# Skipped context columns summed in two halves over 22 trips, and setup work moved out of the space between two passes

**Profiler page.** How to read it: one execution, slowest core, us unless ns; L and a number is a source line. 1 busy time by engine, 2 the same in 40 slices (tenths; PEclk the granted TensorE clock), 3 DMA queues, 4 the chain that set the end, 5 groups by cost and what they waited for, 6 DMA issues and landing times.

```text
span 777.6 us, 23202 instructions
## 1 busy us (share of the span) xinstructions
PE 578.6 (74%) x7465; PEld 422.6 (54%) x7466; DVE 446.1 (57%) x1377; ACT 249.6 (32%) x619; POOL 268.2 (34%) x320
## 2 busy tenths in 40 slices
PE   1588877888479999999775949939849824787870
PEld 1276666777123333333664937838838724676760
DVE  4656666888855551111679588487497452343334
ACT  1555552222134444444023234124124102232320
POOL 5134434456534444443001204304404331333330
PEclk9778999999699999999996969759759656999995
DMA  4198886567257762222000000000000025787865
GB/s 107 22 262 244 245 268 122 133 128 176 53 164 222 228 193 63 62 61 52 1 1 1 5 1 3 28 4 3 30 0 4 30 57 155 239 254 220 267 194 162
DMA packets 86866, 86.74 MB, mean 112 GB/s; under 512 B 11520, under 2 KB 66816, under 8 KB 86800
## 3 DMA queue, kind: packets, MB, share of 16 engines
q1 hardware_dynamic: 66816, 60.35, 30.0%
q10 hardware_dynamic: 17712, 20.81, 8.2%
q0 software_dynamic: 2272, 4.72, 1.7%
HBM read 69.94 MB, written 15.70 MB: 110 GB/s over the span
## 4 chain that ended last, share of the span: by engine, by line
PE 45%; DVE 21%; DMA 15%; SPq 7%; issue 7%; ACTq 1%; DVEq 1%; ACT 1%; POOL 1%; POOLq 0%
PE bank L643 8%; PE bank L751 7%; DMA w_s<-in_W 5%; PE bank L787 5%; DVE mx L1127 4%; PE bank L654 4%; PE bank L637 3%; PE bank L612 3%; PE bank L851 2%; DMA cw<-in_ctxT 2%; DMA kb<-kvd 2%; PE bank L729 2%; DMA hkA<-in_ctxT 1%; PE bank L862 1%; PE bank L599 1%
## 5 line engine op out<-in xcount | busy, mean ns | idle before, releaser
L509 POOL TENSOR_TENSOR q<-qT,head 128x512 f32<-128x512 f32 x138 | 147.1, 1067 | 195.0 <-PE bank L643 89.3
L955 ACT ACTIVATE pT<-bank 128x1024 f32<-128x1024 f32 x69 | 70.6, 1023 | 95.6 <-PE bank L643 95.6
L1127 DVE TENSOR_REDUCE mx<-bank 128x8 f32<-128x1024 f32 x69 | 84.2, 1220 | 17.5 <-PE bank L612 16.4
L612 PE MATMUL bank<-kv,q 64*128 64x128 f32 x1104 | 85.5, 298 | 0.3 <-DVE kv L1123 0.3
L1183 DVE TENSOR_TENSOR state<-state,bank 128x256 f32 x69 | 29.1, 421 | 97.1 <-PE bank L654 96.2
L643 PE MATMUL bank<-q,kb 64*128 64x512 f32 x276 | 80.8, 662 | 3.1 <-DMA kb<-kvd 1.9
L612 PEld LDWEIGHTS bank<-kv,q 64*128 64x128 f32 x1104 | 71.8, 199 | 9.3 <-issue 2.0
L558 POOL DMA_INDIRECT pairs<-ys,dest x39 | 37.3, 957 | 78.1 <-DVE ys L1451 77.8
L546 POOL TENSOR_TENSOR a1T<-eye,mdT 128x256 f32<-128x256 f32 x16 | 13.0, 811 | 148.1 <-DVE mdl L1340 148.1
L851 PE MATMUL bank<-xT,w_s 128*128 128x128 f32 x312 | 46.3, 294 | 20.1 <-DMA w_s<-in_W 19.9
L599 PE MATMUL bank<-cw,wk 128*128 128x128 f32 x138 | 35.7, 343 | 32.7 <-DMA cw<-in_ctxT 22.2
(11 more groups left out here) (313 smaller groups left out, 1102.8 us busy)
## 6 DMA issues: line engine op xcount, KB each, us to landing
hkB<-in_ctxT SPq DMA_DIRECT2D x32, 384.0 KB, 3.3
hkA<-in_ctxT SPq DMA_DIRECT2D x32, 352.5 KB, 5.0
w_s<-in_W SPq DMA_DIRECT2D x39, 256.0 KB, 3.6
w_s<-in_W ACTq DMA_DIRECT2D x39, 256.0 KB, 3.7
kvd<-kv ACTq DMA_DIRECT2D x69, 132.0 KB, 3.6
vb<-kvd SPq DMA_DIRECT2D x69, 68.0 KB, 1.9
cw<-in_ctxT SPq DMA_DIRECT2D x69, 64.0 KB, 3.0
mk<-in_mask SPq DMA_DIRECT2D x69, 64.0 KB, 3.6
```

The source lines that it names most:

```text
L509: return pool.tensor_tensor(q8[s][:], qT[:, bass.ds(b * S, S)].unsqueeze(1).to_broadcast([P, PAIRS, S]), head8[:].unsqueeze(2).to_broadcas ...
L612: mm = pe.matmul(EB[s][:, half, p * P:p * P + P], q8[s][r, 2 * p:2 * p + 2, :], kv[s][r, 0:KW], start=True, stop=True)
L955: act.activation(pT[s][:].rearrange("k p n -> k (p n)"), EB[s].rearrange("k h n -> k (h n)"), ACT.Exp).then_inc(s_exp, 1)
L1127: dve.tensor_reduce(mx[s][:], EB[s].rearrange("p h (j k) -> p (h j) k", k=KW), AX.X, ALU.max, negate=True).then_inc(s_nb, 1)
```

**Starting point.**

| what | before |
|---|---|
| time, median of 3 runs | 778.95 us (775.39 to 780.63) |
| profiled execution | 779.31 us, span 777.6 us |
| mean granted TensorE clock | 0.869 |
| TensorE busy | 578.6 us (74%) |
| VectorE busy | 446.1 us (57%) |
| ScalarE busy | 249.6 us (32%) |
| GpSimd busy | 268.2 us (34%) |
| DMA moved | 86.74 MB, mean 112 GB/s |
| first pass (energies, L612) | 1104 matmuls, 85.5 us busy |
| `hkA` loads | 32 of 352.5 KB |

**Task.**

```python
energy = jnp.einsum('bhqd,bhkd->bhqk', q, k)              # B=32, 16 heads of 8, Sq=64, Sk=1601
energy = jnp.where(mask == 0, jnp.float32(1e-20), energy)
attention = jax.nn.softmax(energy / jnp.sqrt(jnp.float32(HEAD_DIM)), axis=3)
out = jnp.einsum('bhqk,bhkd->bhqd', attention, v)
...
x = x + _L0_xattn_ref(ctx_1024, ctx_1024, _layernorm(x, axis=-1), mask_Bx1x1xS2_ik0, Wq, Wk, Wv, Wo, bo)
x = x + _L0_attn_ref(_layernorm(x, axis=-1), Ww, Wr, decay, log_alpha)
x = x + _L0_ffn_ref(_layernorm(x, axis=-1), Wg, W1, b1, W2, b2)
```

**Modification.** The 705 columns are cut into 353 and 352. The first halves of the 32 batches are loaded and summed in trips 0 to 10, the second halves in trips 11 to 21, into `ws2`, which is added to `ws[..., 0]` at the end of the second pass. The first three loads are issued before the work table is ready. The number of trips has a lower bound of 23 in place of 12. Clearing `state`, filling the row numbers in `xs`, and adding the bias to `x_all` go from VectorE to GpSimd, the first two to the preamble, the third to the space between the passes. The decay masks go from VectorE's preamble to the space between the passes. GpSimd's first query blocks of the second pass wait for the last split.

```diff
+HALF = (ACTKEYS + 1) // 2
+HALFTRIPS = SUMTRIPS + 1
+LASTHALF = 2 * HALFTRIPS
+LEAST = LASTHALF + 1
...
-            hkA = [sb(f"hkA{s}", [P, ACTKEYS], stack=st1) for s in range(R)]
+            hkA = [sb(f"hkA{s}", [P, HALF], stack=st1) for s in range(R)]
...
+            for s in range(R):
+                sp.dma_start(hkA[s][:], ctxT[s, :, 0:HALF]).then_inc(s_hk[s], 16)
             sp.wait_ge(s_tab, 1)
...
-            for s in range(R):
-                sp.dma_start(hkA[s][:], headA(s)).then_inc(s_hk[s], 16)
-            def fill_a(it, sums):
+            def fill_a(it, sums, second=False):
                 for s, (cols, held_keys) in enumerate(windows(it + 1)):
                     sp.wait_ge(s_v, R * it + 1 + s)
                     sp.dma_start(cw[s][:], cols).then_inc(s_cw[s], 16)
                     sp.wait_ge(s_kTm, R * it + 1 + s)
                     sp.dma_start(mk[s][:], held_keys).then_inc(s_mk[s], 16)
                     if s < sums:
-                        sp.wait_ge(s_sumA, R * it + 1 + s)
-                        sp.dma_start(hkA[s][:], headA(R * it + R + s)).then_inc(s_hk[s], 16)
+                        if second:
+                            sp.wait_ge(s_sumA, R * it + s)
+                            sp.dma_start(hkA[s][:, 0:ACTKEYS - HALF], headA(R * it + R + s - R * HALFTRIPS, True)).then_inc(s_hk[s], 16)
+                        else:
+                            sp.wait_ge(s_sumA, R * it + 1 + s)
+                            sp.dma_start(hkA[s][:], headA(R * it + R + s, False)).then_inc(s_hk[s], 16)
...
-            with sp.Fori(SUMTRIPS, n - 1) as it:
+            sp.wait_ge(s_sumA, B)
+            fill_a(HALFTRIPS - 1, R, True)
+            with sp.Fori(HALFTRIPS, LASTHALF - 2) as it:
+                fill_a(it, R, True)
+            fill_a(LASTHALF - 2, B - R * SUMTRIPS, True)
+            with sp.Fori(LASTHALF - 1, n - 1) as it:
                 fill_a(it, 0)
...
             for s in range(R):
                 pool.memset(vb[s][:, KVC - KW:VPAD], 0.0).then_inc(s_init, 1)
+            pool.memset(state[:], 0.0).then_inc(s_init, 1)
+            pool.tensor_copy(xs[:, :, D:D + 1].rearrange("p t c -> p (t c)"), pair2[:]).then_inc(s_rows, 1)
+            pool.tensor_copy(xs[:, :, D + 2:D + 4], pair2[:].unsqueeze(2).to_broadcast([P, TILES, 2])).then_inc(s_rows, 1)
...
             firsts = words(pool, BATCH_, 0, B - 1)
+            pool.wait_ge(s_split, 3)
             for s in range(R):
                 pool.wait_ge(s_E, R * n)
                 blocks_of(firsts[s], s).then_inc(s_q8b, 1)
+            pool.wait_ge(s_wb, 176)
+            pool.tensor_tensor(x_all[:], x_all[:], bo_s[:].unsqueeze(1).to_broadcast([P, TILES, P]), ALU.add).then_inc(s_rows, 1)
...
                     if s < sums:
-                        act.wait_ge(s_hk[s], 16 * it + 16)
+                        k = i - R * HALFTRIPS if second else i
+                        before = len(range(s, B, R)) - HALFTRIPS if second else 0
+                        width = ACTKEYS - HALF if second else HALF
+                        total = ws2[:, bass.ds(k, 1)] if second else ws[:, bass.ds(k, 1), 0:1].rearrange("p a c -> p (a c)")
+                        act.wait_ge(s_hk[s], 16 * it + 16 + 16 * before)
...
-            dve.wait_ge(s_dcy, 3 + 2 * MH)
-            for q_, (m, pw_) in enumerate(((upD, powU), (up, powU), (loD, powL), (loO, powL))):
-                v.step(dve.tensor_tensor(m[:], shape2[:, q_, :].unsqueeze(1).to_broadcast([P, MH, S]), pw_[:], ALU.mult))
...
-            v.step(dve.memset(state[:], 0.0))
-            dve.wait_ge(s_wb, 176)
-            v.step(dve.tensor_tensor(x_all[:], x_all[:], bo_s[:].unsqueeze(1).to_broadcast([P, TILES, P]), ALU.add))
-            v.link(dve.tensor_copy(xs[:, :, D:D + 1].rearrange("p t c -> p (t c)"), pair2[:]))
-            v.step(dve.tensor_copy(xs[:, :, D + 2:D + 4], pair2[:].unsqueeze(2).to_broadcast([P, TILES, 2])))
             dve.wait_ge(s_emx, 1)
             v.link(dve.tensor_tensor(esk[:], esk[:], flag[:].unsqueeze(1).to_broadcast([P, PAIRS, B]), ALU.mult))
             v.link(dve.tensor_tensor(nesk[:], esk[:], ind_s[:, :, SUMS].unsqueeze(1).to_broadcast([P, PAIRS, B]), ALU.mult))
+            dve.wait_ge(s_dcy, 3 + 2 * MH)
+            for q_, (m, pw_) in enumerate(((upD, powU), (up, powU), (loD, powL), (loO, powL))):
+                v.step(dve.tensor_tensor(m[:], shape2[:, q_, :].unsqueeze(1).to_broadcast([P, MH, S]), pw_[:], ALU.mult))
...
-            dve.wait_ge(s_sumA, B)
+            dve.wait_ge(s_sumA, 2 * B)
+            v.link(dve.tensor_tensor(ws[:, :, 0], ws[:, :, 0], ws2[:], ALU.add))
```

More of the change, by code:

```diff
@@ L170, in build @@
             mk = [sb(f"mk{s}", [P, KW], I32, stack=st1) for s in range(R)]
-            hkA = [sb(f"hkA{s}", [P, ACTKEYS], stack=st1) for s in range(R)]
-            hkjunk = sb("hkjunk", [P, ACTKEYS], stack=st1)
+            hkA = [sb(f"hkA{s}", [P, HALF], stack=st1) for s in range(R)]
+            hkjunk = sb("hkjunk", [P, HALF], stack=st1)
             hkB = [sb(f"hkB{s}", [P, CHUNKS, KW], stack=st1) for s in range(R)]
@@ L185, in build @@
             wsum = sb("wsum", [P, B], stack=st1)
+            ws2 = sb("ws2", [P, B], stack=st1)
             rd, wr_ = ([sb(f"{n}{s}", [P, 4, PAIRS], stack=st1) for s in range(2)] for n in ("rd", "wr_"))
@@ L232, in build @@
         s_tab = sem("table_ready")
+        s_rows = sem("rows_prepared")
         s_ends = sem("ends_blanked")
@@ L324, in _ @@
                 sp.dma_start(la_s[MD * h:MD * h + MD, :], log_alpha[h:h + 1].partition_broadcast(MD)).then_inc(s_dec, 16)
+            for s in range(R):
+                sp.dma_start(hkA[s][:], ctxT[s, :, 0:HALF]).then_inc(s_hk[s], 16)
             sp.wait_ge(s_tab, 1)
-            n = sp.value_load(npairs[0:1, 0:1], min_val=SUMTRIPS + 2, max_val=B * WINDOWS // R + 1)
+            n = sp.value_load(npairs[0:1, 0:1], min_val=LEAST, max_val=B * WINDOWS // R + 1)
             def windows(t):
@@ L333, in windows, with headA @@
                         for b, k0 in zip(words(sp, BATCH_, R * t, B - 1), words(sp, START_, R * t, SK - KW))]
-            def headA(i):
-                return ctxT[bass.ds(i, 1), :, 0:ACTKEYS].rearrange("a p n -> p (a n)")
+            def headA(i, second):
+                lo, hi = (HALF, ACTKEYS) if second else (0, HALF)
+                return ctxT[bass.ds(i, 1), :, lo:hi].rearrange("a p n -> p (a n)")
             def headB(i):
@@ L373, in _ @@
                 sp.dma_start(vb[s][:, 0:KVC - KW], kvd[s, :, KW:KVC]).then_inc(s_vb[s], 16)
-            sp.wait_ge(s_init, R + 2)
+            sp.wait_ge(s_init, R + 3)
             for t in range(3):
@@ L501, in _ @@
                 pool.memset(vb[s][:, KVC - KW:VPAD], 0.0).then_inc(s_init, 1)
+            pool.memset(state[:], 0.0).then_inc(s_init, 1)
+            pool.tensor_copy(xs[:, :, D:D + 1].rearrange("p t c -> p (t c)"), pair2[:]).then_inc(s_rows, 1)
+            pool.tensor_copy(xs[:, :, D + 2:D + 4], pair2[:].unsqueeze(2).to_broadcast([P, TILES, 2])).then_inc(s_rows, 1)
             pool.wait_ge(s_tab, 1)
             pool.wait_ge(s_qT, TOK // 512)
-            n = pool.value_load(npairs[0:1, 0:1], min_val=SUMTRIPS + 2, max_val=B * WINDOWS // R + 1)
+            n = pool.value_load(npairs[0:1, 0:1], min_val=LEAST, max_val=B * WINDOWS // R + 1)
             def blocks_of(b, s):
@@ L592, in _ @@
             pe.wait_ge(s_qT, TOK // 512)
-            n = pe.value_load(npairs[0:1, 0:1], min_val=SUMTRIPS + 2, max_val=B * WINDOWS // R + 1)
+            n = pe.value_load(npairs[0:1, 0:1], min_val=LEAST, max_val=B * WINDOWS // R + 1)
             def keys_values(i, s, arrived, first=False):
@@ L667, in trip_b @@
                         weighted(R * it + s - 1, (s + 2) % R, 16 * it + (16 if s else 0), None if first and s == 1 else R * it + s - 1)
-            last = pe.value_load(npairs[0:1, 1:2], min_val=R * (SUMTRIPS + 2) - 1, max_val=B * WINDOWS + R)
-            pe.wait_ge(s_init, R + 2)
+            last = pe.value_load(npairs[0:1, 1:2], min_val=R * LEAST - 1, max_val=B * WINDOWS + R)
+            pe.wait_ge(s_init, R + 3)
             pe.wait_ge(s_mr, 96)
@@ L907, in _, with values @@
             act.wait_ge(s_tab, 1)
-            n = act.value_load(npairs[0:1, 0:1], min_val=SUMTRIPS + 2, max_val=B * WINDOWS // R + 1)
+            n = act.value_load(npairs[0:1, 0:1], min_val=LEAST, max_val=B * WINDOWS // R + 1)
             window_regs = fresh_registers(act)
             fetch(act, WINDOW_, 0, window_regs)
-            def values(it, sums, first=False):
+            def values(it, sums, first=False, second=False):
                 for s in range(R):
@@ L926, in values @@
                     if s < sums:
-                        act.wait_ge(s_hk[s], 16 * it + 16)
+                        k = i - R * HALFTRIPS if second else i
[3 more added lines that the diff above has]
+                        act.wait_ge(s_hk[s], 16 * it + 16 + 16 * before)
                         if not (first and s == 0):
```

(26 more changed lines are left out.)

**Forecast.** The prediction took DMA load and VectorE's 6.05 us a trip to bound the first pass. From 779 us it took about 12 for the pass and 5 for the gap, giving 762 us, range 752 to 771.

**Outcome.** The edit cost 1.1% of the run time.

The changed kernel takes 792.24 us (median; 781.65 to 801.76) against 780.66 us for the kernel before in the same runs. The ratio is 1.0109, with a 95% interval of 1.0078 to 1.0141: 1.1% slower, where 2% faster was forecast. It compares the fast runs alone, without those over 1.5% above the fastest of their kernel (seven of 19 after, one of 19 before), and so is smaller than the ratio of the two medians. The profiled execution has a span of 790.5 us against 777.6.

A forecast was written before the change was run, and what follows sets the result against it.

The forecast's parts named there:

- The loaded trips are long because the DMA engines are 84% busy; half a load costs 1.6 us.: First pass: DMA engines busy 6.7 us in a loaded trip, 3.5 in a free one; half the difference is 1.6 us.
- The new trip takes 6.5 us.: First pass: 22 trips at 6.5 us, 143 us against 153, a gain of 10; limits 6.05 and 7 us a trip.
- The early first loads: Start of the first pass: three halves in flight before the work table is ready save most of a 5.0 us wait.
- The 2 us expected as lost in the wait at the seam between the halves: First pass: a wait for all first halves at the seam gives some 2 us of the gain back.
- The 7.9 us that I took for a loaded trip: First pass before the change: eleven trips loading skipped columns, from about 36 to 123.3 us, take 7.9 us each.
- The clearing goes to the preamble, where GpSimd has time.: Gap behind the first pass: VectorE's 7.1 us clearing of the state moves to GpSimd's preamble, part of the gap's 5 us gain.
- The gap gets 5 us shorter.: Between the passes: clearing and bias moved to GpSimd, short decay masks instead, splits no longer disturbed; gain 5 us.
- The strongest way to a slower kernel: First pass: half-length rows make all 22 trips take 7.9 us; 20 us more, less 5 and 3, 791 us.
- a chance of 0.03: Whole kernel: the chance given to a result slower by over 1%; faster by over 1% had 0.88, within 1% 0.09.

**Why the prediction was wrong.**

**The main cause.** The first pass became 9.1 us longer (162.3 to 171.4 us) because SyncE has to issue a load for each of the 32 batches twice, and SyncE's issue work, not the loading, sets the length of a trip that holds such loads. A trip with nine issues and two reads of the work table takes its sequencer 7.21 us, with no wait in it; a trip without such loads takes 6.05 us. With the loads cut to 16 columns, so that nearly all their bytes went but every issue stayed, the first pass still took 169.1 us and the kernel 786.14. With the issues gone too the pass took 148.1, and the kernel 769.44 us. Both were timed once, but the 21 us between the passes are ten times the 2 us by which such a stretch differs from one kernel to another with the same work in it. With the halves alone and all the other work where it was, the kernel was as much slower as the whole change: ratio 1.0112 (1.004 to 1.0185) against 1.0109 (1.0078 to 1.0141). The rest of the longer span is a start 6.1 us later, less 1.9 us won between and in the second pass and 0.5 behind it.

**"The loaded trips are long because the DMA engines are 84% busy; half a load costs 1.6 us."** This step failed, and the forecast hung on it. The share was high beside the bottleneck, not as the bottleneck: the kernel before issued its 29 loads of the steady part from 42.2 to 110.5 us, 7.3 us for three, and after the change the 29 first halves were issued from 45.5 to 114.1 us, 7.35 for three, at half the bytes each. A half load cost not a share of the DMA engines' time but its issue, 0.54 us of SyncE's. The trace of before already had the evidence. The waits of SyncE's queue between 60 and 110 us, in the trips with such loads, were two rows:

```profile
SPq L348 <- PE bank L602: 1.5, 2, 1.0
SPq L350 <- DVE kv L1123: 0.7, 2, 0.4
```

and between 125 and 185 us, in the trips without them, one:

```profile
SPq L350 <- DVE kv L1123: 3.1, 9, 0.4
```

That is 2.2 us of waiting in 50 and 3.1 in 60. So the queue was nearly full in both kinds of trip, and the waits alone do not tell them apart; the sum does. In a trip of 6.05 us with six issues it waited 0.3 us. Windows were issued 1.20 us apart there (142.21 and 143.41 us), and 1.73 us apart where a load of skipped columns came between them (93.50 and 95.23), so such a load costs 0.53 us. Three of them on top of 5.75 us of work give 7.3 us a trip, an estimate from the trace of before alone, and it would have turned the sign of the forecast.

**"The new trip takes 6.5 us."** It takes 7.1 to 7.35. A loaded trip is as long as before, and there are 22 of them, not 11. In figures: 11 more trips at 7.2 in place of 6.05 are 12.7 us. The early first loads save 2.6 at the start: SyncE issues the first window load of the second trip 10.8 us behind the first projection, before 13.4. That leaves 10.1; measured are 10.6 us with the halves alone and 9.1 with the whole change. The 2 us expected as lost in the wait at the seam between the halves did not show: the trip at the seam, with its eleven weight loads, took 10.8 us before and 10.4 after. The 7.9 us that I took for a loaded trip was not a steady pace either: it held the first wait for loads and the seam, where SyncE issues eleven weight loads.

**"The clearing goes to the preamble, where GpSimd has time."** GpSimd had time, but VectorE had not. GpSimd's clearing holds VectorE's operation on the variances for 5.93 us instead of 0.17, the first pass starts 6.1 us later, and nothing in the sum stood for that. With the clearing alone back on VectorE the operation took 0.17 us and the pass started at 35.1 us in place of 40.9. The Trainium skill, page "SBUF — State Buffer", section "Who interferes with whom", says that VectorE in a two-port mode, which its scalar-operand form can enter, and GpSimd exclude each other for the whole of an instruction. This trace agrees (both end within 0.03 us). The measured hold goes further than the rule: with the clearing cut into eight instructions it lasted for the whole train of them, 6.54 us, and not for one.

**"The gap gets 5 us shorter."** Right in direction, too large. The maxima's last part is ready 3.1 us behind the start of the final minimum of the energies (`nm`), before 4.3, now that GpSimd waits for it: two of the splits take 0.29 and 0.43 us in place of 0.81 and 1.15. TensorE's wait of 3.5 us for the first addition is gone, and from `nm` to the second weighted sum are 18.0 us in place of 20.4. But the rows that the DMAs make of the split maxima land later: TensorE's first instruction of the pass comes 10.6 us behind `nm`, before 8.6. Their landing took 6.7 us in the median, before 4.4. Gap and second pass together gained 1.9 us, no more than those 2 us. The late landing comes with the moved work and not with the halves: in the kernel with the halves alone it took 4.1 us, in all that have the moved work 5.5 us or more. It is not the clearing, since with that back on VectorE it took 6.5. Which of the other moves does it was not tested.

**"The strongest way to a slower kernel: rows of half the length move so badly that all 22 trips are as long as the loaded ones, 791 us."** All 22 trips did become that long, but for another reason, and that 791 us lie near the measured 792.24 is luck. Nearly all the bytes of the half loads taken away won 2.3 us in the whole pass. The 791 us hold 17 us more for the pass (measured 9.1) and 5 less for the gap (1.9), and nothing for the late start (6.1). I gave slower a chance of 0.03 because I had only the bytes to make it likely.

**How the moved work counts.** Beside the halves it adds 3.4 us of span in the profiled executions (790.5 against 787.1): 6.2 lost in the preamble, 1.5 regained in the first pass and 1.9 in the gap and second pass, with 0.6 lost in the rest. Only the loss in the preamble is clear of the 2 us by which a stretch varies, and the timed runs cannot tell the sum from nothing. With the clearing alone back on VectorE the kernel was no faster either (792.01 us, span 790.2): of the 5.8 us gained in the preamble the gap and second pass lost 4.2 and the first pass 1.3.

**What to carry to other kernels.**

Before cutting transfers into smaller ones, add up what the issuing queue does in one turn of the loop, with the new issues in it, and compare the sum with the turn as it is. A queue that waits little is near its limit even where another engine sets the pace, and three more issues can make it the bottleneck, whatever the DMA share says; here a load then cost its issue, not its bytes. Moving the issues to another engine is no way out where somebody waits for what stands behind them in its in-order stream: with the half loads issued by ScalarE the kernel took 807.13 us. Work put on GpSimd "for free" must be laid against what VectorE does in that same stretch, even where it touches other data and is cut into pieces: here it cost 5.8 us before the first pass.

**What the runs showed of the hardware.**

- One issue takes 0.33 us of SyncE's sequencer, and with its semaphore wait, address and gaps about 0.55 us (window, mask and half load of one item were issued at 150.94, 151.51 and 152.05 us of the kernel after); a read of three words of the work table takes 0.66 to 0.79. The Trainium skill, page "DMA: Bandwidth & Descriptors", section "Issuing engines are not separate DMA queues", calls the sequencer time that several issuing engines save usually small against the DMA itself. Here it decided: with nine loads of 2.8 to 3.6 us landing time in flight side by side, 7.2 us of issue work a trip set the pace.
- A single operation of VectorE on 128x16 elements, which takes 0.17 us alone, was held for 5.93 us by one clearing on GpSimd, and for 6.54 us by eight back-to-back ones of 0.93 us each (7.41 over 8). The other way round, three query blocks on GpSimd took 11.10 us beside a clearing of 7.10 us on VectorE, and 3.61 us where nothing cleared.
- The kind of operation matters. In the kernel after, with the clearing of `mall` on GpSimd from 205.99 us for 6.92, VectorE's operations kept their times:

```profile
206.52 0.17 DVE L1158 TENSOR_TENSOR mst<-mst,mx 128x8 f32 x1 [0.22 <-DVE mx L1152]
206.72 0.29 DVE L1148 SCALAR_TENSOR_TENSOR kv<-mk,bank 128x128 f32<-128x128 int32 x1
```

- With an operation on GpSimd that reads SBUF too, it was different. While GpSimd added the bias (4.67 us), a 128x256 product on VectorE took 4.72 us instead of 0.41:

```profile
219.25 4.67 POOL L546 TENSOR_TENSOR x_all<-x_all,bo_s 128x2048 f32<-128x2048 f32 x1
219.49 4.72 DVE L1198 TENSOR_TENSOR up<-shape,powU 128x256 f32<-128x256 f32 x1
```
